# A pixel-clustering and windowed-attention kernel on eight cores: a bank of their own for some transposed probabilities, and the row divisions, copies and input statistics moved between engines and supersteps

### What does this kernel compute?

```python
def reference(x, ...):                          # x: 32 x 192 x 56 x 56, float32
    x = x + _L0_conv_ref(_gn(x), ...)           # clustering layer
    x = x + _L1_conv_ref(_gn(x), ...)           # 7 x 7 windowed attention layer
    return x

def _gn(v, G=32, eps=1e-5):                     # 6 channels x 56 x 56 pixels a group
    g = v.reshape(B_, G, C_ // G, H_, W_)
    m = jnp.mean(g, axis=(2, 3, 4), keepdims=True)
    s = jnp.var(g, axis=(2, 3, 4), keepdims=True)
    return ((g - m) / jnp.sqrt(s + eps)).reshape(v.shape)

def _L0_conv_ref(x, W1, b1, Wv, bv, W2, b2, alpha, beta):
    val, xq = conv1x1(x, Wv, bv), conv1x1(x, W1, b1)
    # 8 heads of 32, 2 x 2 folds of 28 x 28 pixels, 2 x 2 centres (pooled 14 x 14) in each
    sim = jax.nn.sigmoid(beta + alpha * jnp.einsum('bmc,bnc->bmn', cn, xn))   # cosines
    mask = jax.nn.one_hot(jnp.argmax(sim, axis=1), 4, axis=1)
    sim = sim * mask
    agg = jnp.einsum('bmn,bnc->bmc', sim, vf) + center_values
    agg = agg / (mask.sum(axis=-1, keepdims=True) + 1.0)
    return conv1x1(unfold(jnp.einsum('bmn,bmc->bnc', sim, agg)), W2, b2)

def _L1_conv_ref(x, qkv_w, qkv_b, proj_w, proj_b, bias_table):
    # q, k, v by 1x1 convolution, 6 heads of 32; every query sees its 7 x 7 neighbours
    attn = jnp.stack([... 49 shifted dot products ...], axis=2) + bias_table.T[None, :, :, None, None]
    attn = jax.nn.softmax(attn, axis=2)
    out = sum(attn[:, :, i][:, :, None] * vp[:, :, :, dy:dy + H, dx:dx + W] for i, (dy, dx) in windows)
    return jnp.einsum('bcyx,oc->boyx', out, proj_w) + proj_b[None, :, None, None]
```

### Which lines change?

The second duo's transposition becomes a job of its own, in one of the psX banks, in the supersteps whose plan is empty or begins with a mean or the sums; its copies signal by parity of the duo. VectorE copies the second duo right behind the superstep's first job (inside it for keys of pair 2, between its two halves), ScalarE ahead of the next exponents. VectorE divides also in supersteps 7 to 9 and 32 to 36, and copies the second duo in superstep 22. The squares of the quarters go from supersteps 2, 3, 4 and 6 (two in each) to 2 to 6 with one, two, two, one and two, and the last quarter is pooled at the end of superstep 5, not early in 6.

```diff
@@ -84,7 +84,7 @@
 MEAN0, CENTRE, CHUNKS, SUMS, OUT, MEAN1, HEAD = 7, 8, 11, 26, 28, 32, 33
 COSINES, MINIMA, FIRSTS_OF, MASKS = (18, 23), (19, 24), (20, 25), (21, 25)
-ADDED, SQUARED = (1, 2, 3, MEAN0 - 1), (2, 3, 4, MEAN0 - 1)
+ADDED, SQUARED = (1, 2, 3, 5), ((2, 3), (3, 4), (4, 5), (6, 6))
 FEATS = SUMS - 5 - CHUNKS + 1
 BANDS = {2: (1, 4), 3: (5, 9), 4: (10, 14), 5: (15, 20), 6: (21, 25)}
@@ -151,6 +151,8 @@
 def plan():
     jobs = {g: [] for g in range(-SS, SS * B + ATTEND + 3)}
+
+    alone = {g: [("turn",) + divmod(2 * (g - TURN) + 1, STEPS)] for g in range(TURN, SS * B + TURN)}
     cluster = [cluster_jobs(img) for img in range(B)]
     attention = [attention_jobs(img) for img in range(B)]
     for g in jobs:
@@ -162,6 +164,8 @@
         for n in range(max(len(own), len(middle))):
             mixed += middle[n:n + 1] + own[n:n + 1]
         jobs[g] = lead + mixed + end
+        if not jobs[g] or jobs[g][0][0] in ("mean", "sums"):
+            jobs[g] = alone.get(g, []) + jobs[g]
     return jobs
@@ -169,7 +173,7 @@
 END = max(JOBS) + 1
 BY = {"qk": ("act", "dve", "dve"), "v": "act", "proj": "dve", "shift": "dve", "mean": "dve", "centres": "dve",
       "spread": "dve", "pixels": "dve", "feat": "act", "tok": "dve", "sums": "dve", "simT": "dve", "sumsT": "dve",
-      "agg": "dve", "gout": "dve", "out0": "dve"}
+      "agg": "dve", "gout": "dve", "out0": "dve", "turn": "turned"}
 def emptier(job):
@@ -195,7 +199,11 @@
-    return "dve" if g < SS * (B - 1) and CHUNKS <= g % SS < MINIMA[1] else "pool"
+
+    k = g % SS
+    if g >= SS * (B - 1):
+        return "pool"
+    return "dve" if MEAN0 <= k <= CENTRE + 1 or CHUNKS <= k < MINIMA[1] or k >= MEAN1 else "pool"
@@ -204,7 +212,7 @@
 def copier(g):
-    return "act" if g < SS * (B - 1) and CHUNKS <= g % SS < MEAN1 else "dve"
+    return "act" if g < SS * (B - 1) and CHUNKS <= g % SS < MEAN1 and g % SS != COSINES[1] - 1 else "dve"
 def for_scalar(g):
@@ -358,9 +366,12 @@
         s_rden = Signal("row_sums_inverted", SS)
         s_norm = Signal("probabilities_divided", SS)
         s_tr = Signal("probabilities_turned", STEPS)
-        s_trs = Signal("turned_probabilities_copied", STEPS)
+        s_trs = [Signal(f"turned_probabilities_copied_{n}", SS) for n in range(2)]
         s_av = Signal("attention_ready", 2 * NBAND)
         s_on = Signal("attention_copied", 3 * NBAND)
+
+        def turned_bank(img, d):
+            return psX[INDEX["turn", img, d] % 3] if ("turn", img, d) in INDEX else psT
         def probabilities(k):
@@ -643,7 +654,7 @@
             def copy_turned(img, d):
                 m = 256 * len(DUOS[d])
                 act.wait_ge(s_tr.sem, s_tr.at(img, d + 1))
-                nc.scalar.activation(probT[:, d % 2, 0:m], psT[0:KA, 0:m], ACT.Copy).then_inc(s_trs.sem, 1)
+                nc.scalar.activation(probT[:, d % 2, 0:m], turned_bank(img, d)[0:KA, 0:m], ACT.Copy).then_inc(s_trs[d % 2].sem, 1)
             def copy_attention(img, d):
@@ -748,11 +759,11 @@
                 for job in mine[0:1]:
                     empty(job)
-                for img, d in now[1:2]:
-                    exponent(img, d, 0)
                 if copier(g) == "act":
                     for img, d in turned[1:2]:
                         copy_turned(img, d)
+                for img, d in now[1:2]:
+                    exponent(img, d, 0)
                 for job in mine[1:2]:
                     empty(job)
                 for img, d in now[1:2]:
@@ -764,12 +775,13 @@
                     scale_query_bias()
                 if lay:
                     for n, at in enumerate(SQUARED):
-                        if k != at:
-                            continue
-                        if n == 0:
-                            act.wait_ge(s_emp["dve"].sem, EMPTIED["shift", own, 0])
-                        act.wait_ge(s_x[own % 2][n].sem, 16 * (own // 2 + 1))
-                        squares(own, 2 * n, [(0, n), (1, n)])
+                        for t in range(2):
+                            if k != at[t]:
+                                continue
+                            if n == 0 and t == 0:
+                                act.wait_ge(s_emp["dve"].sem, EMPTIED["shift", own, 0])
+                            act.wait_ge(s_x[own % 2][n].sem, 16 * (own // 2 + 1))
+                            squares(own, 2 * n + t, [(t, n)])
                     for n in range(4):
                         if k == OUT + n:
@@ -820,7 +832,7 @@
             def copy_turned(img, d):
                 m = 256 * len(DUOS[d])
                 dve.wait_ge(s_tr.sem, s_tr.at(img, d + 1))
-                nc.vector.tensor_copy(probT[:, d % 2, 0:m], psT[0:KA, 0:m]).then_inc(s_trs.sem, 1)
+                nc.vector.tensor_copy(probT[:, d % 2, 0:m], turned_bank(img, d)[0:KA, 0:m]).then_inc(s_trs[d % 2].sem, 1)
             def shift(img, g):
                 dve.wait_ge(s_rstd.sem, s_rstd.at(img, g + 1))
@@ -875,7 +887,7 @@
                     dve.wait_ge(s_chain.sem, s_chain.at(img, done + 7))
                     nc.vector.tensor_tensor(sims, won, wide(norms), ALU.mult).then_inc(s_won.sem, 1)
-            def empty(job):
+            def empty(job, amid=lambda: None):
                 dve.wait_ge(s_job.sem, INDEX[job] + 1)
                 kind, img = job[0:2]
                 ps = psX[INDEX[job] % 3]
@@ -892,6 +904,8 @@
                     else:
                         for e in range(2):
+                            if e == 1:
+                                amid()
                             dst = rows(kpad[64 * e:64 * e + 64, 1, :], WP)[:, PAD + QB * b:PAD + QB * b + QB, PAD:PAD + W]
                             last = nc.vector.tensor_scalar(dst, rows(ps[64:128, 0:BAND]), KBIAS(1)[64:128], None, ALU.add)
                         last.then_inc(done, 1)
@@ -972,15 +986,19 @@
                                                    accum_out=osum[:, t, n % 8:n % 8 + 1]).then_inc(done, 1)
-            def before_jobs(img, k):
-
-                for a, at in enumerate(ADDED):
+            def add_rows(img, k, quarters):
+                for a in quarters:
+                    at = ADDED[a]
                     if k != at:
                         continue
                     dve.wait_ge(s_x[img % 2][a].sem, 16 * (img // 2 + 1))
                     for t in range(2):
                         v = xbuf[img % 2][0:HC, t, a * POOL * W:(a + 1) * POOL * W].rearrange("p (r b c) -> p b r c", b=4, c=POOL)
                         nc.vector.tensor_reduce(psums[:, t, 4 * a:4 * a + 4], v, AX.XY, ALU.add).then_inc(s_pool.sem, 1)
+
+            def before_jobs(img, k):
+
+                add_rows(img, k, (0, 1, 2))
                 if k == CENTRE:
                     shift(img, 0)
@@ -1015,6 +1033,7 @@
             def after_jobs(img, k):
+                add_rows(img, k, (3,))
                 if k == MEAN0 - 1:
                     channel_sums(img, 0)
                 if k == CENTRE:
@@ -1074,14 +1093,26 @@
                         dve.wait_ge(s_job.sem, INDEX[job] + 1)
                         chunk(job[2] + 2)
                 own = [job for job in JOBS[g] if emptier(job) == "dve" and job not in urgent]
-                for job in own[0:1]:
+                second = duos(g - TURN)[1:2] if copier(g) == "dve" else ()
+
+                def copy_second():
+                    for img, d in second:
+                        copy_turned(img, d)
+
+
+                early = [job for job in own if job == JOBS[g][0]]
+                if early and early[0][0] == "qk" and early[0][3] == 2:
+                    empty(early[0], copy_second)
+                else:
+                    for job in early:
+                        empty(job)
+                    copy_second()
+                late = [job for job in own if job not in early]
+                for job in late[0:1]:
                     empty(job)
-                if copier(g) == "dve":
-                    for img, d in duos(g - TURN)[1:2]:
-                        copy_turned(img, d)
                 if lay:
                     amid_jobs(*lay)
-                for job in own[1:]:
+                for job in late[1:]:
                     empty(job)
                 if lay:
                     after_jobs(*lay)
@@ -1103,7 +1134,13 @@
                 for _ in range(n):
                     mm_t(psS[0][:, 0:128], id_s[:, :], id_s[:, :])
+            def copied(img, d):
+                pe.wait_ge(s_trs[d % 2].sem, s_trs[d % 2].at(img, d // 2 + 1))
+
             def emptied(job):
+                if job[0] == "turn":
+                    copied(job[1], job[2])
+                    return
                 pe.wait_ge(s_emp[emptier(job)].sem, EMPTIED[job])
                 if job[0] == "qk" and job[3] == 2:
                     pe.wait_ge(s_two.sem, s_two.at(job[1], job[2] + 1))
@@ -1113,6 +1150,10 @@
                 if INDEX[job] >= 3:
                     emptied(ORDERED[INDEX[job] - 3])
                 ps = psX[INDEX[job] % 3]
```

(28 more changed lines are left out.)

### What does the profiler show before the change?

The page is one execution under the profiler, slowest core; times in us unless marked ns, Lnnn a source line. Parts: engine busy times, 40 slices in busy tenths (PEclk is TensorE's granted clock), DMA queues, the critical chain, the costliest instruction groups (busy, mean ns, idle before and its releaser), DMA issues.

```text
span 998.9 us, 28586 instructions; the slowest of 8 cores (992.5 to 998.9 us)
## 1 busy us (share of the span) xinstructions
PE 911.0 (91%) x10800; PEld 613.7 (61%) x10800; DVE 635.4 (64%) x2202; ACT 606.0 (61%) x1990; POOL 366.7 (37%) x268
## 2 busy tenths in 40 slices
PE   2889888999999999999989899999999899999987
PEld 1666556666665756666665655676666666666654
DVE  5566468566766586755866677755776656666563
ACT  3272476656657477556668658565676556566673
POOL 4140025366522224267522222465632222233341
PEclk9999989999999899999999999999999899999998
DMA  7131302130140311221222132201112030311220
GB/s 178 33 80 32 70 15 60 27 82 8 47 104 17 85 50 54 53 46 36 53 59 56 44 83 67 54 15 40 33 36 65 15 91 25 76 55 48 60 47 29
DMA packets 58863, 53.16 MB, mean 53 GB/s; under 512 B 10196, under 2 KB 55960, under 8 KB 58728
## 3 DMA queue, kind: packets, MB, share of 16 engines
q1 hardware_dynamic: 57380, 50.64, 21.0%
q10 hardware_dynamic: 1348, 0.71, 0.3%
HBM read 31.11 MB, written 20.28 MB: 51 GB/s over the span
## 4 chain that ended last, share of the span: by engine, by line
PE 74%; DVE 10%; ACT 7%; issue 5%; POOL 2%; DMA 1%; ACTq 0%; DVEq 0%; POOLq 0%
PE bank L1293 14%; PE bank L1120 11%; PE bank L1177 10%; PE bank L1282 9%; PE bank L1134 8%; PE bank L1259 7%; PE bank L1128 7%; PE bank L1235 3%; ACT probT L646 3%; ACT sq L672 2%; DVE probT L823 2%; ACT prob L637 2%; DVE kpad L896 1%; DVE msc L815 1%; PE bank L1204 1%
## 5 line engine op out<-in xcount | busy, mean ns | idle before, releaser
L601 POOL TENSOR_TENSOR prob<-prob,rden 128x784 f32<-128x784 f32 x109 | 163.7, 1502 | 386.8 <-DVE rden L1061 386.8
L637 ACT ACTIVATE prob<-msc,nmx 128x196 f32<-128x196 f32 x588 | 263.5, 450 | 22.4 <-DVE nmx L815 11.4
L646 ACT ACTIVATE probT<-bank 112x512 f32<-112x512 f32 x211 | 125.1, 593 | 209.6 <-PE bank L1293 209.5
L815 DVE CUSTOM_DVE_ANT_0 msc<-bank,bmask 128x196 f32<-128x196 f32 x588 | 176.8, 356 | 70.8 <-PE bank L1282 69.2
L1293 PE MATMUL bank<-id_s,prob 128*112 128x128 f32 x1176 | 188.1, 283 | 25.3 <-ACT probT L646 21.4
L1293 PEld LDWEIGHTS bank<-id_s,prob 128*112 128x112 f32 x1176 | 126.8, 135 | 82.0 <-issue 62.9
L569 POOL TENSOR_TENSOR nrm<-nrm,nhalf 112x16 f32<-112x16 f32 x46 | 133.9, 2924 | 66.6 <-DVE nrm L1000 66.6
L1120 PE MATMUL bank<-xband,qk_s 96*128 96x448 f32 x336 | 140.9, 543 | 0.0
L1282 PE MATMUL bank<-kpad,qwin 32*64 32x196 f32 x2352 | 133.8, 338 | 0.8 <-DVE kpad L891 0.8
L1177 PE MATMUL bank<-wq,xtok 97*112 97x288 f32 x448 | 122.4, 412 | 3.4 <-ACT vst L700 1.7
L1259 PE MATMUL bank<-probT,vring 112*32 112x64 f32 (+1 forms) x4704 | 106.5, 224 | 18.8 <-DVE probT L823 13.3
(11 more groups left out here) (139 smaller groups left out, 1029.2 us busy)
## 6 DMA issues: line engine op xcount, KB each, us to landing
vring<-value_map SPq DMA_DIRECT2D x256, 73.5 KB
value_map<-vst SPq DMA_DIRECT2D x56, 168.0 KB
out<-xbuf SPq DMA_DIRECT2D x56, 168.0 KB, 2.1
xbuf<-in_x SPq DMA_DIRECT2D x12, 672.0 KB, 6.0
xbuf<-in_x SPq DMA_DIRECT2D x4, 336.0 KB, 7.5
mask_scratch<-in_table SPq DMA_DIRECT2D x48, 1.5 KB
wq<-in_w1t ACTq DMA_DIRECT2D x2, 192.0 KB
mask_scratch<-bmask SPq DMA_DIRECT2D x1, 294.0 KB
```

The lines of the kernel that those rows point to most:

```text
L601: nc.gpsimd.tensor_tensor(four, four, rden[:, k % 2, :, None].broadcast_to([128, 4, NK]), ALU.mult)\
L637: last = nc.scalar.activation(prob[:, n % PROBS, j, 0:NK], msc[:, n % SCORED, j, :], ACT.Exp, bias=nmx[:, n % SCORED, j:j + 1], scale=-1.0 ...
L646: nc.scalar.activation(probT[:, d % 2, 0:m], psT[0:KA, 0:m], ACT.Copy).then_inc(s_trs.sem, 1)
L815: last = nc.vector.tensor_tensor_reduce(out=msc[:, n % SCORED, j, :], in0=psS[j][:, NK * (n % 2):NK * (n % 2) + NK], in1=bmask[:, pair, :] ...
```

### How fast was the old version?

| | |
|---|---|
| time, median of 3 | 1000.28 us |
| profiled execution, its own time | 1000.66 us |
| its span on the slowest core | 998.9 us (cores 992.5 to 998.9) |
| PE busy | 911.0 us, 91% |
| DVE busy (VectorE) | 635.4 us, 64% |
| ACT busy (ScalarE) | 606.0 us, 61% |
| POOL busy (GpSimd) | 366.7 us, 37% |
| chain that ended last | PE 74%, DVE 10%, ACT 7%, issue 5%, POOL 2% |

### What was expected?

TensorE was taken to bound the kernel, busy 91% of the span, with the gain in its waits: 1000.3 - 7 (bank) - 6 (copies, statistics) + 3 (given back) = about 990 us, between 983 and 997 in 8 of 10 cases.

### Did it help?

The edit saved 2.5% of the run time.

| | before | after |
|---|---|---|
| time, median of 4 runs | 1000.56 us | 976.12 us |
| ratio (95% interval) | | 0.9753 (0.9736 to 0.9771) |
| span, slowest core | 998.9 us | 973.9 us |
| span, median of the two dies' cores | 995.0, 995.1 us | 965.2, 965.5 us |
| PE busy | 911.0 us | 904.5 us |

PE has the same 10800 matmuls as before. On the slowest core it is busy 6.5 us less and idle 18.5 us less (87.9 us of the span before, 69.4 after), so most of the time came out of its waits.

The account below looks back on a forecast made before the run.

Parts of the forecast that it names:

- the two places of the gain: TensorE's waits: second transposition for ScalarE's first copy (21.4 us in 37 waits), attention matmuls for the second copy (13.3 and 5.1).
- The bank of its own for the second transposition: Sixteen supersteps beginning with no job, the means or the sums: 9.3 us, counted as 7 because ScalarE is nearly as long.
- The price of 0.58 us: Wait per lone second transposition for the first copy, taken as 21.4/37; over sixteen supersteps 9.3 us.
- Order of the copies and statistics: Second copies put ahead of later jobs, sums moved to superstep 5's end, squares thinned out: 6 of 18.4 us gained.
- one wait of 0.94 us: Superstep 6: PE waits 0.94 us as pool sums (1.81 us) and two key copies (1.39) stand ahead of the second copy.
- Three microseconds were charged for VectorE's divisions: Supersteps 7 to 9 and 32 to 36: divisions about 1 us each; first copies, means and centres may give back 3.
- The feared stall at the late load: After superstep 5: a late last-quarter load stalls VectorE, up to 4 us in each of two images; 1004 us, slower 0.07.

### Why was the prediction too small?

The direction and the two places of the gain were right, its size was not: 10 us were forecast, with 983 to 997 us as the range, and 24.4 came, to 976.12 us. The main cause of the outcome is two waits of TensorE that went away together: the wait of a superstep's second transposition for the copy of the first out of the same bank, and the wait of the attention matmuls for the second copy, late in VectorE's or ScalarE's order. A kernel with only the bank for the lone transpositions and the new order of the copies took 0.9742 of the time before, the whole change 0.9753.

Below, a superstep's undisturbed length is the shortest distance, over the eight cores, from its first scores to the next one's; the tail runs from the last superstep's scores to the end.

- **The bank of its own for the second transposition of sixteen supersteps with no job in front was counted at 7 us; it brought 15.4 when it was the only change.** Two steps of this failed. The price of 0.58 us was the mean of 37 waits, 21 of them behind a side job and only 0.1 to 0.7 us long; at each of the sixteen lone ones PE waited 0.78 us, and it lost the pipelining of the two transpositions on top, so that supersteps without another job shrank by 0.92 to 0.96. And 9.3 us were cut to 7 because ScalarE was thought nearly as long as PE in supersteps without a job. It was nearly as long, but still the shorter, and took nothing away: its exponents start every 0.44 us, since the 0.19 us of the accumulator read overlap the next one, which makes about 2.4 us with the copy, and those supersteps went from 3.40 us to between 2.43 and 2.48. From the first scores to the last this made 10.3 us undisturbed. The tail, which the prediction did not price by itself, gave 3.4 more (20.3 to 16.9 us), about half of it because the final projection no longer ran at a lowered clock: its eight matmuls took 4.8 to 5.2 us on every core before and 3.2 on every core after. The remaining 1.7 us are differences in clock and start between two slowest cores. With the bank kept and only the wait for the first copy put back, the time was 988.8 us.
- **Order of the copies and statistics: 6 us were counted, a third of the 18.4 us that the attention matmuls waited.** The order of the copies alone took 12.1 us out of the undisturbed supersteps. The price was read from one wait of 0.94 us, and just there the reading failed: with the new order alone that wait fell to 0.28, but superstep 7, in which it stands, kept its length (5.35 us before, 5.37 with the order alone), since PE then waited 0.50 us for ScalarE's first copy. In the whole change supersteps 6 and 7 together are 0.2 us longer than before. The gain lay elsewhere, above all in the last image, which the prediction did not look at: there VectorE has little to do, and still the copy stood in its queue behind a projection or key copy whose matmuls came later, or behind both halves of a pair-2 key copy. Ten of the first 26 supersteps of that image lost 0.4 to 0.7 us each to it, 6.0 in sum. As measured time, that part alone gave 7.8 us (0.9922), because the clock fell three times on its slowest core.
- **Three microseconds were charged for VectorE's divisions; they cost the time nothing, and the median core gained by them.** A division took 0.98 us on VectorE, as estimated. With the old divisions put back the time was 0.9764 of before, no different from the change. But the median of the eight cores was 969.2 and 969.6 us with the old divisions and 964.0 to 965.3 in the change: in superstep 33 TensorE had waited 1.10 us for GpSimd's division of 1.49 us, and with VectorE dividing the superstep is 0.38 us shorter undisturbed and loses less to the clock.
- **The statistics, which the change names, are nearly neutral:** with the old ones the time was 0.9734 of before. They save 1.13 us in superstep 3 of two images and give back 0.55 in superstep 7 of three.
- **The feared stall at the late load did not come.** It was issued at 373.4 us, and the sums that need it began at 382.1 behind the key copy without a wait.
- **The clock is not the main cause, but it has a share.** The undisturbed supersteps take 22.4 us less between first and last scores, with superstep 33, which has most of the falls, left out. Between the slowest cores of the two profiled executions, 18.4 of the 25.0 us lie in these supersteps, 5.3 in superstep 33 and 4.3 in the tail, and 3.1 are lost again by a later start. A fall in superstep 33 costs 1.3 to 3.0 us, and it was met in 17 of 24 cases before (three images, eight cores) and in 7 of 24 after. After the change the slowest core, at a mean clock of 0.974, was some 8.5 us behind the median cores, which gained 29.6 and 29.8 us.

### What carries over to other kernels?

Price a wait in the superstep where the change removes it, with its own row and the distance between two neighbouring marks, not by the mean of its group: short waits in covered places drag the mean down. Then ask what PE would wait for next in the same superstep: a wait that vanishes can leave its superstep as long as it was. Look for an instruction that stands in an in-order queue behind one whose input comes later; moving a ready copy ahead of it adds no work and pays where the other's input is late and nothing else holds PE up. And on eight cores, compare superstep by superstep with the shortest core, and the median core as well, before trusting a difference of one per cent between slowest cores.

### What did the runs show of the hardware?

The granted clock fell although TensorE was never idle for long at a stretch. With the new order of the copies as the only change, on the slowest core, around the second mean of the second image, its longest single wait was 1.10 us; it was busy 3.22 and 2.68 us of two stretches of four, near the end of the second the clock fell, and then four microseconds ran at 0.50 of full speed, that is at 1.2 GHz. Another core, with the same instructions and the same 1.10 us wait, kept 1.00 throughout. The superstep took 10.18 us with the fall and 7.30 without. What decides between the two cores is not shown. The Trainium skill has the same two levels, 1.2 and 2.4 GHz, in "TensorE: Matmul & The Clock Gate", Part 1 on the clock gate; the 0.50 and 1.00 of the rows agree.

On ScalarE, an exponent with a row sum shows 0.45 us and an accumulator read of 0.19 us, but four in a row start 0.44 to 0.46 us apart. The two rows must not be added.

A small VectorE operation was stretched while GpSimd divided. In superstep 33, the one on 96 x 2 elements behind the second mean took 1.45 us beside GpSimd's division (550.48 to 551.93 us, the division 550.42 to 551.91), and 0.15 us in the change, where VectorE divides and GpSimd is idle at that time. That the one holds up the other is read from these rows; no run tested it by itself.

The bank for the lone transpositions met a new limit in superstep 29 of the last image: a strip of values landed 0.8 to 1.9 us too late for PE on the eight cores, so that superstep took 3.36 to 5.53 us where it had taken 3.40 to 3.50 before. What an earlier load would bring was not tried.
